# The bias of an attention's row maxima moves from TensorE to DVE

## The diff under test

The bias leaves the max step's products. A table `spread`, 128 x 1744, holds at [p, x] the bias for distance p - x; four small products and four ScalarE copies make it once, from two small input tables. DVE's `tensor_reduce` is replaced by `tensor_tensor_reduce`, which adds 1024 columns of that table, from an offset that depends on the query and key tiles modulo 720, to the PSUM scores and takes the maximum, with a bf16 tile as its full-size output. Since the 1024 keys must now be contiguous, the two partition halves of K hold halves of 512 keys, not alternating tiles of 128; the K projection, the key bias rows and the choice of the V tile follow. The order of steps changes from max, exp, max, exp, (max,) pv, pv to max, exp, exp, max, (max,) pv, pv.

```diff
@@ attention0_steps
         for p in range(PAIRS):
-            for u in (2 * p, 2 * p + 1):
-                i = next(ahead, None)
-                if i is not None:
-                    steps.append(("max", g + 1, i))
-                steps.append(("exp", g, u))
-            if p < 2:
-                i = next(ahead, None)
-                if i is not None:
-                    steps.append(("max", g + 1, i))
+            i = next(ahead, None)
+            if i is not None:
+                steps.append(("max", g + 1, i))
+            steps += [("exp", g, 2 * p), ("exp", g, 2 * p + 1)]
+            for i in itertools.islice(ahead, 2 if p in (1, 3) else 1):
+                steps.append(("max", g + 1, i))
...
+PERIOD = 720
+SPREAD = PERIOD + 1024
+LOWEST = -3e38
...
-        mx = sb("mx", [P, 2, SUB, N // 1024, 2])
+        mx = sb("mx", [P, 2, SUB, N // 1024])
+        spread_p, spread_k = sb("spread_p", [4, P]), sb("spread_k", [4, SPREAD])
+        beta4 = sb("beta4", [4, 1])
+        spread, with_bias = sb("spread", [P, SPREAD]), sb("with_bias", [P, 1024], BF16)
...
@@ TensorE: setup
+                pe.wait_ge(spread_in, 16 * 3)
+                pe.wait_ge(spread_step, 1)
+                for i, bank in enumerate(spread_banks):
+                    mm = pe.matmul(bank[:, 0:QUARTER], spread_p[:, :], spread_k[:, i * QUARTER:(i + 1) * QUARTER],
+                                   start=True, stop=True)
+                mm.then_inc(spread_mm, 1)
...
-                            x = XT[half(im), c * 1024:(c + 1) * 1024].rearrange("c (n a q) -> c n a q", a=2, q=P)
+                            x = XT[half(im), c * 1024:(c + 1) * 1024]
                             for a in range(2):
-                                mm = pe.matmul(bank[half(a), im, :], w[half(im), 2 * C:3 * C], x[:, :, a, :],
+                                mm = pe.matmul(bank[half(a), im, :], w[half(im), 2 * C:3 * C], x[:, a * QB:(a + 1) * QB],
                                                start=True, stop=True)
...
@@ TensorE: max step
                         for a in range(2):
-                            pe.matmul(max_ps[:, a, :], QH[half(a), im, qs], KL[half(a), im, ks], start=False, stop=False)
-                        for a in range(2):
-                            mm = pe.matmul(max_ps[:, a, :], QB_rows[half(a, BIAS_ROWS), qs],
-                                           KM_rows[half(a, BIAS_ROWS), ks], start=False, stop=True)
+                            mm = pe.matmul(max_ps[:, a, :], QH[half(a), im, qs], KL[half(a), im, ks], start=False, stop=True)
                         mm.then_inc(max_mm, 1)
...
@@ ScalarE: setup
+                act.wait_ge(spread_mm, 1)
+                for i, bank in enumerate(spread_banks):
+                    act.activation(spread[:, i * QUARTER:(i + 1) * QUARTER], bank[:, 0:QUARTER], ACT.Copy).then_inc(spread_ready, 1)
...
@@ DVE
+                dve.tensor_scalar(spread_k[:, :], spread_k[:, :], beta4[:, 0:1], None, ALU.mult).then_inc(spread_step, 1)
...
-                        dve.tensor_reduce(mx[:, g % 2, s, cp, :], max_ps[:, :, :], AX.X, ALU.max).then_inc(max_read, 1)
+                        start = (cp * 1024 - (g % NQ * SUB + s) * P) % PERIOD
+                        dve.tensor_tensor_reduce(
+                            with_bias[:, :], max_ps[:, :, :].rearrange("p a q -> p (a q)"), spread[:, start:start + 1024], 1.0, LOWEST,
+                            ALU.add, ALU.max, mx[:, g % 2, s, cp:cp + 1]).then_inc(max_read, 1)
```

More of the change, by code:

```diff
@@ L6 @@
 from contextlib import ExitStack
+import itertools
 import numpy as np
@@ L364, in attention0_stage @@
         QB_rows = sb("q_rows", [C + BIAS_ROWS, N], BF16)
-        KE_rows, KM_rows = (sb(n, [C + BIAS_ROWS, N // 2], BF16) for n in ("k_exp_rows", "k_max_rows"))
+        KE_rows = sb("k_exp_rows", [C + BIAS_ROWS, N // 2], BF16)
         table, rest = sb("table", [P, P]), sb("table_rest", [P, P])
@@ L381, in attention0_stage @@
         fin_ps = ps("fin_ps", [P, QB])
+        spread_in, spread_step, spread_mm, spread_ready = (
+            sem("spread_in"), sem("spread_step"), sem("spread_mm"), sem("spread_ready"))
         w_in, table_in, rows_zero, nm_zero = sem("w_in"), sem("table_in"), sem("rows_zero"), sem("nm_zero")
@@ L393, in attention0_stage @@
         fin = fin_ps[:, 0:SUB * (C + 1)].rearrange("p (s c) -> p s c", s=SUB)
+        spread_banks = [max_ps[:, 0, :], max_ps[:, 1, :], o_ps[:, :], fin_ps[:, :]]
+        QUARTER = SPREAD // len(spread_banks)
         loads_w = 8
@@ L400, in _ @@
                 sp.dma_start(beta[:, :], t["at0_beta"]).then_inc(table_in, 16)
+                sp.dma_start(beta4[:, :], t["at0_beta4"]).then_inc(spread_in, 16)
+                sp.dma_start(spread_p[:, :], t["at0_spread_p"]).then_inc(spread_in, 16)
+                sp.dma_start(spread_k[:, :], t["at0_spread_k"]).then_inc(spread_in, 16)
                 sp.dma_start(table[:, :], t["at0_table"]).then_inc(table_in, 16)
@@ L406, in _ @@
                 sp.dma_start(bv[:, :], t["at0_bv"].broadcast_to([P, C])).then_inc(w_in, 16)
-                sp.dma_start(KM_rows[:, :], t["at0_k_max_rows"]).then_inc(k_rows_in, 16)
                 sp.dma_start(KE_rows[:, :], t["at0_k_exp_rows"]).then_inc(k_rows_in, 16)
@@ L459, in _ @@
                             pe.wait_ge(kl_ready, N // 1024)
-                            pe.wait_ge(q_rows_in, 16 * 2 * len(QUERY_PARTS))
-                            pe.wait_ge(k_rows_in, 32)
+                            pe.wait_ge(spread_ready, len(spread_banks))
                         else:
@@ L497, in _ @@
                             pe.wait_ge(v_ready, N // 1024)
+                            pe.wait_ge(q_rows_in, 16 * 2 * len(QUERY_PARTS))
+                            pe.wait_ge(k_rows_in, 16)
                         qs, ks = slice(j * QB, (j + 1) * QB), slice(u * P, (u + 1) * P)
@@ L512, in _ @@
                         for a in range(2):
-                            mm = pe.matmul(o_ps[half(a), :], V[:, g // NQ, 2 * u + a, :], probs[:, n_pv % PROBS, a, :],
+                            mm = pe.matmul(o_ps[half(a), :], V[:, g // NQ, u // SUB * 2 * SUB + a * SUB + u % SUB, :], probs[:, n_pv % PROBS, a, :],
                                            start=(u == 0), stop=(u == UNITS - 1))
@@ L602, in _ @@
                 dve.wait_ge(table_in, 32)
+                dve.wait_ge(spread_in, 16 * 3)
+                dve.tensor_scalar(spread_k[:, :], spread_k[:, :], beta4[:, 0:1], None, ALU.mult).then_inc(spread_step, 1)
                 dve.tensor_scalar(table[:, :], table[:, :], beta[:, 0:1], None, ALU.mult).then_inc(table_step, 1)
@@ L642, in _ @@
                         dve.wait_ge(max_read, MAX_STEPS * (g + 1))
-                        dve.tensor_reduce(nm[:, 0, :], mx[:, g % 2, :, :, :].rearrange("p s c a -> p s (c a)"), AX.X,
+                        dve.tensor_reduce(nm[:, 0, :], mx[:, g % 2, :, :], AX.X,
                                           ALU.max, negate=True).then_inc(nm_step, 1)
@@ L1919, in key_bias_rows @@
     rows[0, MAX_ROW:MAX_ROW + 3] = 1
-    tiles = rows.reshape(2, BIAS_ROWS, NT // 2, 2, P)
-    out = np.zeros((2, C + BIAS_ROWS, NT // 2, P), low_type)
+    tiles = rows.reshape(2, BIAS_ROWS, N // 1024, 2, QB)
+    out = np.zeros((2, C + BIAS_ROWS, N // 1024, QB), low_type)
     out[:, 0:BIAS_ROWS], out[:, C:] = tiles[:, :, :, 0], tiles[:, :, :, 1]
     out = out.reshape(2, C + BIAS_ROWS, N // 2)
-    return {"at0_k_exp_rows": out[0], "at0_k_max_rows": out[1]}
+    return {"at0_k_exp_rows": out[0], "at0_spread_p": table[:, 0:P], "at0_spread_k": np.tile(table[:, 0:PERIOD], 3)[:, 0:SPREAD]}
 def decay_tables():
@@ L2008, in layouts @@
         "at0_beta": np.repeat(f("L0_attn_beta"), P // 2)[:, None],
+        "at0_beta4": np.repeat(f("L0_attn_beta"), 2)[:, None],
         "at0_table": bias_table().reshape(P, -1),
```

## The program it belongs to

```python
Q = jnp.einsum('bsd,ed->bse', x, Wq) + bq          # K and V alike; x is (2, 4096, 64)
attn = jnp.einsum('bse,bte->bst', Q, K) / sqrt_d
absdiff = jnp.abs(idx[:, None] - idx[None, :])
for n, T in enumerate((24.0, 720.0)):
    bias = bias + beta[n] * jnp.cos(2 * pi * absdiff / T)
scores = jax.nn.softmax(attn + bias[None, :, :], axis=-1)
return jnp.einsum('bst,bte->bse', scores, V)
```

## The kernel as it stood

| what | value |
|---|---|
| median of 3 runs | 2918.96 us (2914.11 to 2923.88) |
| the profiled execution: its time, its span | 2918.93 us, 2917.1 us |
| TensorE, DVE, ScalarE, GpSimd busy | 88%, 62%, 44%, 33% |
| mean granted TensorE clock | 0.959 |
| one query block (from one copy of `o_ps` at 800.72 us to the next at 853.74 us) | 53.02 us |
| value products of two exp steps, as the timeline merges them | 1.94 us |
| one GpSimd addition of probabilities (L593) | 2.352 us |
| first max step's DVE reduction | at 219.78 us |

### Profiler output for the unedited kernel

One profiled execution on the slowest core, in us unless ns is written; L12 is line 12 of the kernel. 1 busy time (PEld: TensorE's weight loads), 2 busy tenths in 40 slices (PEclk: granted clock), 3 DMA queues, 4 the chain that ended last, 5 costly groups with the idle time before them and its releaser, 6 DMA issues. The chain is left out here.

```text
span 2917.1 us, 37203 instructions
## 1 busy us (share of the span) xinstructions
PE 2562.7 (88%) x14606; PEld 971.6 (33%) x14606; DVE 1812.4 (62%) x2758; ACT 1280.0 (44%) x1484; POOL 969.2 (33%) x748
## 2 busy tenths in 40 slices
PE   7028999999999996999967789999999999869998
PEld 0013333333333333333345543333333333233332
DVE  1966444444444425666565668999888885038887
ACT  3022333333333333555423466666666666743332
POOL 1933766766767671000014882100000001110000
PEclk9998999999999996999978799999999999969999
DMA  7000000000000001000000000000000000010000
GB/s 121 6 22 1 1 1 1 1 1 1 1 1 1 1 1 29 1 1 1 1 11 9 1 1 1 1 1 1 1 1 1 1 1 1 1 31 4 8 8 11
DMA packets 36967, 21.10 MB, mean 7 GB/s; under 512 B 31791, under 2 KB 35631, under 8 KB 36341
## 3 DMA queue, kind: packets, MB, share of 16 engines
q1 hardware_dynamic: 36794, 18.73, 3.3%
HBM read 16.02 MB, written 2.49 MB: 6 GB/s over the span
## 5 line engine op out<-in xcount | busy, mean ns | idle before, releaser
L1137 DVE TENSOR_REDUCE at_mx<-at_max_ps 128x1 f32<-128x512 f32 (+3 forms) x1152 | 669.8, 640 | 137.1 <-PE at_max_ps L989 85.8
L1066 ACT ACTIVATE at_probs<-at_exp_ps 128x1024 f32<-128x1024 f32 (+3 forms) x576 | 523.7, 951 | 264.4 <-PE at_exp_ps L1011 204.9
L593 POOL TENSOR_TENSOR at_total<-at_total,at_probs 128x1024 f32<-128x1024 f32 x224 | 527.0, 2352 | 223.6 <-ACT at_probs L554 206.5
L637 DVE TENSOR_REDUCE at_mx<-at_max_ps 128x2 f32<-128x1024 f32 x256 | 313.4, 1224 | 341.8 <-PE at_max_ps L475 340.4
L554 ACT ACTIVATE at_probs<-at_exp_ps 128x1024 f32<-128x1024 f32 x256 | 262.3, 1025 | 552.3 <-PE at_exp_ps L503 551.1
L989 PE MATMUL at_max_ps<-at_KT,at_QT 96*128 96x512 bf16 (+3 forms) x1152 | 369.0, 369 | 4.2 <-DVE at_mx L1137 3.5
L1011 PE MATMUL at_exp_ps<-at_QT,at_KT 99*128 99x512 bf16 (+3 forms) x1152 | 332.5, 366 | 6.6 <-ACT at_probs L1066 5.0
L1401 PE MATMUL moe_up<-XT,moe_w 64*128 64x512 f32 x1280 | 332.4, 634 | 2.7 <-DVE moe_hidden L1537 2.4
L1544 DVE TENSOR_TENSOR moe_hidden<-moe_hidden,moe_gate_ps 128x1024 f32<-128x1024 f32 (+1 forms) x152 | 253.3, 1666 | 113.1 <-ACT moe_hidden L1482 101.5
L1026 PE MATMUL at_o_ps<-at_probs,at_V 128*32 128x512 f32 (+3 forms) x2304 | 289.3, 574 | 11.9 <-ACT at_probs L1066 11.7
L1109 POOL TENSOR_TENSOR at_heads<-at_heads,at_rec 128x1024 f32<-128x1024 f32 x16 | 30.4, 1903 | 742.9 <-DVE at_rec L1155 742.7
(11 more groups left out here) (263 smaller groups left out, 2991.9 us busy)
## 6 DMA issues: line engine op xcount, KB each, us to landing
x_rows<-x_rows_dram SPq DMA_DIRECT2D x8, 504.0 KB
x_chan<-x_chan_dram SPq DMA_DIRECT2D x2, 1024.0 KB
x_rows<-x_rows_dram SPq DMA_DIRECT2D x4, 512.0 KB
out_dram<-U SPq DMA_DIRECT2D x16, 128.0 KB, 1.8
moe_w<-moe_w_dram SPq DMA_DIRECT2D x3, 576.0 KB
moe_w<-moe_w_dram SPq DMA_DIRECT2D x2, 704.0 KB
at_QT<-at_nm_turned SPq DMA_DIRECT2D x48, 4.0 KB
tap_weights_tok<-wd_scratch SPq DMA_DIRECT2D x4, 144.0 KB, 3.1
```

Source lines behind the costliest of these rows:

```text
L593: pool.tensor_tensor(block_sum, block_sum, probs[:, n % PROBS, :, :], ALU.add).then_inc(total_step, 1)
L637: dve.tensor_reduce(mx[:, g % 2, s, cp, :], max_ps[:, :, :], AX.X, ALU.max).then_inc(max_read, 1)
L1066: act.activation(probs[:, units % PROBS, :, c0:QB], exp_ps[slot % 2][:, :, c0:QB], ACT.Exp, scale=HD ** -0.5).then_inc(slot_done, 1)
L1137: dve.tensor_reduce(mx[:, n % 2, h * SUB + s, c:c + 1], max_ps[maxes % MAX_BUFS][:, 0:keys], AX.X, ALU.max).then_inc(max_read, 1)
```

## On the chip

The edit saved 1.5% of the run time.

The changed kernel takes 2874.98 us (median, 2872.69 to 2879.59) against 2918.67 us before, measured beside it: a ratio of 0.9853, 95% interval 0.9838 to 0.9868, or 43.7 us less. The profiled execution spans 2877.8 us. From one copy of `o_ps` to the next, at 370.44 and 420.54 us, a block now takes 50.10 us where it took 53.02, 2.92 us less. Thirteen blocks in a row show that difference, 38.0 us together. From the first maximum to the last copy of `o_ps` the attention took 833.23 us (220.96 to 1054.19) where it took 876.91 (219.78 to 1096.69), 43.7 us less.

The account below looks back on a forecast made before the run. TensorE, in a chain with DVE, was taken to set the first attention's pace; 3.4 + 3.6 - 3.0 - 0.2 - 0.2 = 3.6 us a block, times 15 blocks 54 us, so 2919 - 54 = 2865 us, range 2848 to 2892.

Parts of the forecast that it names:

- The bias products: First attention, TensorE: each maximum's bias product, 0.22 us, is removed; 240 in the loop, about 52 us; 3.4 us a block.
- The old waits for DVE: TensorE between a score and the next maximum: about 0.4 us lost, nine times a block, vanishes; 3.6 us a block.
- Two maxima together without a score between: In two pairs of a block, TensorE waits out a maximum's 1.48 us round trip; 3.0 us a block added.
- The fused operation: DVE's add and maximum over 1024 columns: 1.23 us, perhaps 0.1 more; 0.2 us a block in the sum.
- The first score of a block: TensorE at the new block's first score: waits for its rows, about 0.2 us a block added.
- The slower end that was named: Fused operation and GpSimd's additions exclude each other over SBUF: 56.3 us a block, 3.3 more, or 2968 us; slower 0.08.
- The setup: Before and in the first block: the table costs about 2 us, the first block's cheaper maxima give about as much back.

## Afterwards

### Why the prediction was right, and what its sum lacked

**Main cause.** The kernel got 43.7 us faster because 256 pairs of bias products, 0.22 us a pair, left TensorE, which sets the pace in this stage, while DVE took the bias into an operation as long as the one it replaced (1.224 us each way). With the bias moved and the old order of steps kept, the kernel took 2873.43 us, 46.2 less than the kernel before beside it (2919.58); the whole change took 2874.98. The new order with the bias left on TensorE took 2924.02 us, 4.4 more than the kernel before. So the order brings nothing as it stands: in the traces, one execution of each kernel, it makes the stage from the first maximum to the last block's result 5.7 us longer with the bias on DVE and 6.4 with the bias on TensorE.

**The direction and the range** (2865 us forecast, 2848 to 2892) held; the gain came out at 44 us, not 54. A block gained 2.92 us, where the forecast had 3.6.

**The bias products, 3.4 us a block forecast: right.** Sixteen times 0.2155 is 3.45. With the bias moved and the old order kept, the block fell by 3.04 us, from 53.02 to 49.98: with less work between, TensorE came back to the maxima a little earlier and waited about 0.26 us more a block there, and 0.22 at a block's first score.

**The old waits for DVE, 3.6 us a block forecast to vanish behind two scores or the value products: right.** The profile shows no wait there any more. In one block of the kernel before the nine places held TensorE 3.44 us longer than a score followed by a maximum without a wait does, eight of them 0.41 to 0.44 us and one 0.15. With these sizes a block's sum is 3.45 + 3.44 - 2.99 - 0.22 - 0.86 = 2.82, for 2.92 measured.

**Two maxima together without a score between, 3.0 us a block: right.** The second one's products start 1.50 us after the first one's have gone in, twice a block.

**The fused operation, 0.2 us a block for a tenth of a microsecond more: hardly there.** It takes 1.224 us, as the reduction did, and an instruction of 0.08 us then writes its result. The round trip from TensorE's last product to its next maximum is 1.50 us where it was 1.48.

**The first score of a block, 0.2 us forecast for waiting on its rows of maxima: right.** It waits 0.22 us for its rows, because the max step that used to cover them is one product shorter.

**The step that failed: the sum left out DVE's closing of a block.** The forecast asked what follows a maximum, but not how long the last maximum of a block is before the turn, TensorE's transposition of the block's negated maxima. Between them DVE closes the block with a chain of six small instructions: a reduction, three casts and two subtractions. The new order puts the last maximum one score later. The chain then starts later, its second and third cast stand beside GpSimd's additions, and both are stretched from about 0.2 to 2.27 us (in the kernel before the first took 0.67, the second 2.25 and the third 0.18). The turn comes 2.73 us after the value products, not 1.87. That is 0.86 us a block, 12.0 us in 14 blocks. In the first block all three casts are caught, TensorE waits 3.27 us, and the block takes 4.3 us more than without the long chain. With two casts and two subtractions of that chain left out the wait was gone, a block took 49.24 us and the kernel 2857.6 us, 17 us less than the whole change and somewhat under the 2865 forecast. That run shows that the chain makes the wait. That GpSimd's additions stretch its casts is shown by their ends, which coincide; no run changes the additions.

So the order's account by block, with the bias on DVE, is about 3.7 won (the old waits are a little longer there), 3.0 + 0.86 given back. Without the stall the order is worth 0.74 us a block: 49.24 us with the short chain and the new order, against 49.98 with the old order, in which the turn doesn't wait.

**The slower end that was named was not the case, but its mechanism was there in another place.** The forecast's slower case was that the fused operation and GpSimd's additions exclude each other, for 2968 us. They don't: the fused operation takes 1.224 us in the mean of 256, as long as the reduction that it replaced, and a GpSimd addition 2.359 us, where it took 2.352. What GpSimd does hold up are the small casts (128 x 8 elements, 2.27 us, ending with an addition each time). The Trainium skill, "SBUF — State Buffer", section "Who interferes with whom", says that a DVE instruction with at most one SBUF input and outside its two-port modes doesn't contend with GpSimd, while casts can, and so can instructions with two SBUF inputs against a GpSimd instruction that reads SBUF; whichever issues first has the shared ports for its whole instruction, and the other is blocked. The traces here agree: the fused operation has one input in PSUM and one in SBUF and keeps its 1.224 us; the casts (2.27 us) and, with the order changed alone, the subtractions of two SBUF tiles (2.24 and 2.36 us) are the ones that wait.

**The setup, about 2 us forecast for the table and as much given back by the first block's cheaper maxima: not to be told apart.** The first maximum comes at 220.96 us, 1.2 later than in the kernel before (219.78), but with the same setup it came at 218.79 and 219.73 in two other traces, so that the table's price is lost in what one execution differs from the next. From the first maximum to the first copy of rows of maxima the kernel took 40.88 us, where it took 43.58 before: the first block's cheaper maxima give 2.7 us.

### What to carry to other kernels

Where one engine sets the pace, count what its instructions hold it for, and move work to an engine whose instruction already reads the same data: here a second operand, added to a reduction that had to read PSUM anyway, left its time at 1.224 us. When a list of steps is reordered, check not only the wait that is to go but every chain that hangs on the moved step, here the last maximum, its closing and the turn. As these traces have it, a chain of tiny DVE casts beside a stream of long GpSimd additions should be costed at up to one addition (2.4 us) for each cast that is caught, not at its own 0.2 us.

### What was not expected of the hardware

A DVE cast of 8 elements a partition took 0.185 us alone and up to 2.36 us beside GpSimd's additions, each time until one of them ended. Which instruction of a chain was caught shifted with the order of steps: casts in the kernel after (2.27 us, subtractions 0.17), subtractions with the order changed alone (2.24 and 2.36 us, casts 0.18).

In the traced execution of the changed kernel the wait of 3.27 us before the first block's turn cost more than itself. The next maximum's first pair of products ran for 0.61 us in place of 0.38 or 0.39, and the granted clock over 302 to 321 us was 0.91 in the mean, where the run with the short chain and no wait had 1.00 at the same point: the clock had gone from 2.4 to 1.2 GHz for a while. From the turn to the copy of the block's result (`o_ps`) it took 7.53 us (312.81 to 320.34), and 6.39 without the wait (307.46 to 313.85). At the later turns, with 0.80 us of idle time, the clock stayed up (0.39 us for the same product). The kernel before and the two runs with one part of the change, whose first turn waits 0.85 us at most, also had 1.00 there. That the wait is the reason fits these five traces, one of each kernel; no run lengthens the wait by itself. The stretches as the traces have them, first of the kernel after, then of the run that keeps one of the three parts of the negated maxima:

```profile
302.00:321.00 19.00, 15.73 (x84) 5.40 (x82) 11.92 (x14) 6.50 (x7) 13.07 (x7) 0.91 0.00 0
```
```profile
300.00:314.50 14.50, 14.28 (x84) 4.91 (x82) 4.95 (x10) 6.49 (x7) 13.08 (x7) 1.00 0.00 1
```

The columns are the stretch, its length, the busy us of TensorE, its weight loads, DVE, ScalarE and GpSimd, then the granted clock, the DMA share and GB/s.
